# Products of ones between the chunk products of the first image, and a chunk product moved ahead of a projection

**Profiler page.** How to read it: one execution, slowest core, us unless ns; L and a number is a source line. 1 busy time by engine, 2 the same in 40 slices (tenths; PEclk the granted TensorE clock), 3 DMA queues, 4 the chain that set the end, 5 groups by cost and what they waited for, 6 DMA issues and landing times.

```text
span 187.0 us, 3069 instructions
## 1 busy us (share of the span) xinstructions
PE 175.5 (94%) x1140; PEld 91.6 (49%) x1140; DVE 127.5 (68%) x191; ACT 114.5 (61%) x180; POOL 142.6 (76%) x85
## 2 busy tenths in 40 slices
PE   7976989898999999999999999999999999989992
PEld 7843445444444554447544644556443744444432
DVE  3369566577665976679666976597767956619863
ACT  3586476687765694848486786669464546156601
POOL 4178669898799978998999979997999799960000
PEclk9996599999999999999999999999999999999999
DMA  5550000000000010000000010001000100001002
GB/s 124 183 226 0 0 4 0 2 2 5 0 0 0 2 60 2 0 4 26 32 0 0 5 58 0 4 2 56 0 4 0 38 23 0 2 2 56 4 25 87
DMA packets 3262, 4.84 MB, mean 26 GB/s; under 512 B 704, under 2 KB 1328, under 8 KB 3248
## 3 DMA queue, kind: packets, MB, share of 16 engines
q1 hardware_dynamic: 3248, 4.65, 7.2%
HBM read 2.49 MB, written 2.10 MB: 25 GB/s over the span
## 4 chain that ended last, share of the span: by engine, by line
PE 76%; DVE 12%; POOL 4%; ACT 3%; issue 2%; DMA 1%; SPq 0%; DVEq 0%; POOLq 0%; ACTq 0%
PE attn L791 27%; PE scores L736 21%; PE wide L714 9%; DVE chunk_max L537 8%; POOL prob_sum L290 4%; PE scores L701 3%; PE misc L808 3%; PE scores L814 3%; PE misc L799 2%; PE scores L707 2%; ACT probs L410 2%; DVE den_T L549 1%; DMA max_rows<-max_T 1%; PE attn L701 1%; DVE y_out L679 1%
## 5 line engine op out<-in xcount | busy, mean ns | idle before, releaser
L290 POOL TENSOR_TENSOR prob_sum<-prob_sum,probs 128x1024 f32<-128x1024 f32 x42 | 101.2, 2409 | 5.6 <-POOL prob_sum L290 0.5
L537 DVE TENSOR_REDUCE chunk_max<-wide 128x1 fp32r<-128x1024 f32 x60 | 73.1, 1219 | 34.5 <-PE wide L714 33.9
L410 ACT ACTIVATE probs<-scores 128x1024 f32<-128x1024 f32 x64 | 62.7, 1023 | 29.6 <-PE scores L736 28.4
L791 PE MATMUL attn<-probs,values 128*64 128x512 f32 x256 | 62.0, 605 | 0.0
L714 PE MATMUL wide<-k_hi,q_hi 64*128 64x512 f32 x120 | 29.9, 494 | 3.2 <-DVE chunk_max L537 2.7
L736 PE MATMUL scores<-q_hi,key_hi 64*128 64x512 f32 x128 | 27.9, 430 | 1.1 <-ACT probs L410 0.6
L791 PEld LDWEIGHTS attn<-probs,values 128*64 128x64 f32 x256 | 15.5, 136 | 26.1 <-issue 21.4
L736 PE MATMUL scores<-q_lo,key_hi 64*128 64x512 f32 x128 | 25.7, 395 | 0.0
L736 PE MATMUL scores<-q_hi,key_lo 64*128 64x512 f32 x128 | 25.6, 393 | 0.0
L714 PEld LDWEIGHTS wide<-k_hi,q_hi 64*128 64x128 f32 x120 | 11.5, 187 | 26.2 <-DVE chunk_max L537 20.7
L290 POOL TENSOR_TENSOR prob_sum<-probs 128x1024 f32<-128x1024 f32 x7 | 16.7, 2382 | 7.8 <-ACT probs L410 7.8
(11 more groups left out here) (117 smaller groups left out, 177.1 us busy)
## 6 DMA issues: line engine op xcount, KB each, us to landing
x_T<-in_x_turned_dram SPq DMA_DIRECT2D x8, 256.0 KB, 7.0
out_dram<-y_out SPq DMA_DIRECT2D x7, 256.0 KB, 2.0
out_dram<-y_out SPq DMA_DIRECT2D x2, 128.0 KB, 1.7
max_rows<-max_T SPq DMA_DIRECT2D x14, 4.0 KB
packed<-in_packed_dram SPq DMA_DIRECT2D x1, 192.0 KB, 3.7
packed<-in_packed_dram SPq DMA_DIRECT2D x1, 130.5 KB, 2.7
bp_all<-in_bp_dram SPq DMA_DIRECT2D x1, 32.0 KB, 4.9
beta_all<-in_beta_dram SPq DMA_DIRECT2D x1, 32.0 KB, 6.6
```

The source lines that it names most:

```text
L290: nc.gpsimd.tensor_tensor(prob_sum[b % 2][:, :], so_far[:, :], probs[i][:, :], ALU.add).then_inc(sum_done, 1)
L410: nc.scalar.activation(probs[i][:, :], scores[flip_of(b, i)][:, :], ACT.Exp, scale=SCALE).then_inc(exp_done, 1)
L537: nc.vector.reduce_max(chunk_max[:, p, j:j + 1], made_in[:, :], AX.X).then_inc(max_done, 1)
L791: product = nc.tensor.matmul(attn[x_half * C:(x_half + 1) * C, :], values[b][:, t * C:(t + 1) * C], probs[i][:, x_half * HALF:(x_half + 1) ...
```

**Timings so far.**

| | us |
|---|---|
| median of 3 runs | 189.81 (189.64 to 190.11) |
| profiled execution, its own time | 188.76 |
| its span, first to last instruction | 187.0 |
| PE busy | 175.5 (94%) |
| POOL busy | 142.6 (76%) |
| DVE busy | 127.5 (68%) |
| ACT busy | 114.5 (61%) |
| mean granted TensorE clock | 0.98 |

**Computes.**

```python
xn = group_norm(x, gamma, beta)                    # 8 groups of 8 channels
xf = xn.reshape(B, N, C)                           # B = 8, N = 1024, C = 64
q, k, v = xf @ wq + bq, xf @ wk + bk, xf @ wv + bv
attn = softmax(einsum('bnc,bmc->bnm', q, k) * C ** -0.5)
out = einsum('bnm,bmc->bnc', attn, v) @ wp + bp
return xf + out
```

**Modification.** On PE, four groups of four products of ones stand between chunks 2 and 3, 3 and 4, 4 and 5, and 5 and 6 of image 0. They are written to `scores[1]`, so that a wait for `q_first_done` 2, the last ACT read of `scores[1]`, stands ahead of the first. Chunk 7 moves from behind `project_q(1)` to ahead of it. On ACT the last block of `diag_max` moves ahead of both `round_q(1)`, and `round_keys(1)` moves from ahead of the first `exp_tile` to behind the second. On POOL `split_keys(1)` moves from ahead of the first `sum_probs` to behind the fourth.

```diff
@@ gpsimd
-            split_keys(1)
             for b in range(LAST):
                 s, z = b + 2, b + 3
                 for i in range(1, T):
                     sum_probs(b, i)
                     if b == 0 and i == 3:
                         rstd_of(2)
+                    if b == 0 and i == 4:
+                        split_keys(1)
@@ scalar
             sum_turned(2)
-            round_q(1, 0, attn[:, :])
-            round_q(1, 1, misc[:, :])
-            round_keys(1)
             act.wait_ge(consts_loaded, DMA)
             act.wait_ge(max_done, T)
             nc.scalar.activation(diag_max[:, HALF + 3 * P:PIXELS], identity, ACT.Identity,
                                  scale=chunk_max[:, 0, T - 1:T].bitcast(fp32)).then_inc(last_diag_done, 1)
+            round_q(1, 0, attn[:, :])
+            round_q(1, 1, misc[:, :])
...
                 exp_tile(b, 0)
                 exp_tile(b, 1)
+                if b == 0:
+                    round_keys(1)
@@ tensor
             max_chunk(0, 2, scores[0])
+            pe.wait_ge(q_first_done, 2)
+            keep_warm(scores[1], 4)
             pe.wait_ge(max_done, 2)
             max_chunk(0, 3, wide)
+            keep_warm(scores[1], 4)
             pe.wait_ge(q_hi_done, 2)
             pe.wait_ge(max_done, 3)
             max_chunk(0, 4, scores[0])
+            keep_warm(scores[1], 4)
             pe.wait_ge(max_done, 4)
             max_chunk(0, 5, wide)
+            keep_warm(scores[1], 4)
             pe.wait_ge(max_done, 5)
             max_chunk(0, 6, scores[0])
             pe.wait_ge(q_first_done, 2)
             pe.wait_ge(q_first_lo_done, 2)
             pe.wait_ge(key_lo_done, 1)
             score_terms(0, 0, (0, 1, 2), False)
+            pe.wait_ge(max_done, 6)
+            max_chunk(0, 7, wide)
             pe.wait_ge(xn_done, 1)
             pe.wait_ge(bias_out_done, 1)
             pe.wait_ge(values_done, 1)
             project_q(1, (attn[:, :], misc[:, :]))
-            pe.wait_ge(max_done, 6)
-            max_chunk(0, 7, wide)
```

**Predicted.** PE bounds the kernel, its opening slowed by half clock. Opening 1.6 us less, with ones, POOL and later images 0, taken from the 189.81 median: 188.2 us forecast, chance 0.64, range 186.9 to 190.2.

**Effect.** Run time went down by 0.75%.

| | before | changed |
|---|---|---|
| median of 7 executions each, us | 189.74 (189.52 to 190.11) | 188.41 (187.62 to 194.66) |
| ratio, 95% interval | | 0.9925 (0.9901 to 0.9948) |
| second series, with 29 and 12 executions, us | 189.59 | 188.65 |
| ratio there, 95% interval | | 0.9952 (0.9928 to 0.9976) |

The change makes the kernel 0.5 to 0.75% faster. 188.2 had been forecast. The medians are near it, but the opening did not go as the forecast said, and one execution of seven took 194.66 us. All ratios in this document compare only executions within 1.5% of the fastest one of the same kernel, while medians and extremes include every one.

A forecast was written before the change was run, and what follows sets the result against it.

The forecast's parts named there:

- The half clock of 15.8 to 22.6: Opening, PE: the granted clock falls to half, so TensorE runs some 6.8 us at 1.2 GHz.
- The rival of no change: Opening: timed executions never lose the clock, or lose it with the ones too; 189.8 us, chance 0.11.
- So I cost the groups at nothing: PE between chunks 2 to 6: group 0.87 plus chunk 0.23 is 1.10 us, covered by DVE's 1.14 us reduction.
- The spacing of 0.109: PE in mid-stream at full clock: products' instructions start 0.109 us apart, so a group's eight take 0.87 us.
- The bound on the other side: PE's ones: group of 1.30 us from the chain, 1.53 with its chunk; DVE begins chunk 6 1.0 us later.
- The estimate that the prediction worked out from the Trainium skill: PE's ones: fp32 in four passes of some 81 ns makes a group 1.30 us, giving 189.0 us.
- That rival: PE's ones are dearer, 1.30 us a group; 0.8 of 1.8 us is left at the first exponential: 189.0, chance 0.13.
- chunk 7, ACT's order and POOL: Opening: chunk 7 reduced 2.1 us sooner, first exponential 1.8 sooner, image 1's chunk 1 1.6 sooner; POOL costs 0.
- the two `round_q(1)` are queued behind this wait: ACT: behind the last block's wait for the eighth maximum, they take 0.58 and 0.68 us and end at 22.2.
- The slower rival: The clock falls later, as PE's work thins: 2.5 us more less 1.6 gained, 190.7 us; chance 0.12.
- the new thin stretch: PE from 20.75 to 24.1: two subtractions and one chunk, records of about 1.3 us in 3.35.

The follow-up runs named there:

- the order alone: The changed kernel without the four groups of ones, only the moves on PE, ACT and POOL: ratio 1.001 to the kernel before.
- two products: The changed kernel with two products of ones in each group instead of four: ratio 0.9906 to the kernel before, opening 31.84 us.
- two products, old order: The kernel before with four groups of two products of ones added and none of the moves on PE, ACT and POOL: ratio 0.9925.
- two, q first: The changed kernel with groups of two and both `round_q(1)` ahead of the last `diag_max` block again: ratios 0.9862 and, repeated, 0.9917.
- one product: The changed kernel with groups of one and both `round_q(1)` ahead of the last `diag_max` block again: ratio 0.9951.

**Why the prediction was right, and where it was wrong.**

**Right: what bounds the opening.** The half clock of 15.8 to 22.6 was the cost, and ones between the chunks remove it in most executions. The rival of no change had two conditions. That the executions timed before do not lose the clock is refuted: none of the 73 in the later series has a mean clock above 0.991. That the ones do not hold it is refuted by the row of 12 to 20, for this profile and for the 21 of 31 executions with four products that kept the clock. The passing on of the gain was right too: in all rows of the table the opening follows the first reduction of image 1, to a few hundredths.

**Wrong: "So I cost the groups at nothing".** The step that failed is the size of the ones. I took 0.87 us for a group and 0.23 for the chunk, 1.10 in all; measured were 1.09 and 0.43, 1.52. The spacing of 0.109, counted in mid-stream, was right: two more products, four instructions, cost 0.44 in the runs, 0.11 each. What it left out stands at the two places where one form of product follows the other, some 0.2 in each group and 0.2 in each chunk. The bound on the other side, 1.53 a step, came out true, though from two terms that were both off: 1.30 and 0.23 against 1.09 and 0.43. Its 1.30 was read where the clock was first granted only at 5.6 us, and the same eight instructions took 1.09 in the profile of the order alone, where it was granted at 4.2. Its mechanism came as written: DVE idle ahead of chunks 5 and 6, and the eighth reduction 1.0 us late (9.05 against 8.06 with two products). The estimate that the prediction worked out from the Trainium skill (TensorE: Matmul & The Clock Gate, section Back-to-back issue gap), 1.30 for a group, is about as far above the measured 1.09 as mine was below it. That rival's time, 189.0, is 0.6 above the first median and 0.35 above the second, which is nearer than the forecast's 0.45 below it.

**Right by luck: the number.** By the profiles alone the change gives 0.66 in the opening, which would have put the median at 189.1; the medians moved by 1.33 and 0.94. The profiled execution of before was a good one, 188.76 at a mean clock of 0.98, while many timed ones stood at 0.973 and took 189.5 to 190.8. The timed executions had more half clock to win back than the one I read: of the 73, the 22 with a mean clock of 0.973 have a median of 190.0 us, the 44 with 0.977 to 0.982 one of 189.4. That this is all of the difference was not tested.

**Right: chunk 7, ACT's order and POOL, as times.** With two products, whose step of 1.06 is near the 1.10 that I had assumed for four, all came where forecast: eighth reduction 8.06 (8.07), first exponential at 22.08 (22.15), opening 1.63 shorter (1.6), span 185.4. But their worth was mixed up. Once the clock is full, all of the new order is worth 0.18 (32.02 to 31.84). It is made of a loss and a gain: of "the two `round_q(1)` are queued behind this wait" I saw the delay of the exponential and did not ask what the old place would give, 0.39; and chunk 7 ahead of the projection, with `round_keys(1)` out of the way of the last block, is worth 0.57 (32.02 to 31.45). These two were not tried apart. By the profile of "two products, old order" most of it would be `round_keys(1)`: the eighth reduction is only 0.18 later than with chunk 7 moved, but ACT's block starts 0.72 after its end (20.90 to 21.62), behind `round_keys(1)`, which had waited for POOL until 21.10.

**The slower rival, a fall in the new thin stretch from 20.75 to 24.1:** the held profile shows none, and the lost one had its fall long before. Nor was the fall at 15.8 in the kernel before one long idle gap of PE: a chunk came every 1.14 us there. Three of the twelve executions in the second series did lose the clock somewhere, two of them with a mean of 0.991 and 189.5 and 189.7 us; where, no profile shows. What the record also has is a loss of another kind. The profile on record, windows and timeline:

```profile
4.26:7.67 3.41, 3.39 (x29) 2.86 (x28) 0.61 (x4) 1.72 (x6) 0.56 (x1) 1.00 0.36 116
...
15.00:20.00 5.00, 5.00 (x20) 3.86 (x18) 3.19 (x4) 3.23 (x8) 3.57 (x6) 0.50 0.02 3
20.00:24.70 4.70, 4.70 (x18) 3.51 (x18) 2.26 (x2) 0.00 (x0) 0.40 (x1) 0.50 0.00 0
```

```profile
18.08 2.08 PE L816 MATMUL scores<-ones 128*128 128x128 f32 x8
20.09 0.79 PE L716 MATMUL scores<-k_hi,q_hi 64*128 64x512 f32 x2
```

```profile
20.93 1.23 DVE L539 TENSOR_REDUCE chunk_max<-scores 128x1 fp32r<-128x1024 f32 x1 [1.51 <-PE scores L716]
23.66 1.23 DVE L539 TENSOR_REDUCE chunk_max<-wide 128x1 fp32r<-128x1024 f32 x1 [1.51 <-PE wide L716]
```

The clock was granted, taken back at 7.7 before the new ones come, and stayed half to 24.7. At half clock a group takes 2.0 us, the step is 2.73 (20.93 to 23.66; with two products 1.87, in the first profile of "two, q first"), and the opening 50.65 - 13.35 = 37.30. Of the changed kernel's 19 executions two took 194.7 with a mean clock of 0.953. The kernel before has been seen in it once too, with the same mean clock of 0.953 at 190.85, only 1.3 over its median: I take it that this is because it has no ones between its chunks, but there is no profile of that execution. With two products such executions took 192.7 and 193.6. Ones that are free at full clock, as two are, are the path at half clock.

**What to carry to other kernels.**

Filler work that holds a clock has a price in the place where it stands: measure the step of filler and real work together, at full and at half clock, and use the least filler that holds the clock, since here two products and the new order shortened the opening by 1.6 us and four gave back 1.0 of it. Look at how many executions keep the clock beside the ratio, which mixes them. Price each part of a change alone: here one part gave nearly all, and another cost 0.4 us inside an order that gained 0.2. And compare from an event inside the program rather than from the start of the span, if the start itself wanders by some tenths.

**What was not expected of the hardware.**

- PE was busy without a gap from 15 to 24.7 us with ones and chunks, and the granted clock stayed 0.50 all that time; at the start of the same execution ones alone stood under a clock that was granted at 4.3 us. Why it was taken back at 7.7 is open: another kernel with the same instructions up to there, and the clock granted at 4.2, kept it to 14.4.
- The first reduction of image 0 starts anywhere from 10.87 to 11.75 us with the same instructions ahead of it, depending on when the clock is first granted (4.1 to 6.7 us). That is a spread of 0.9 us between profiles whose clock was not taken back before 14 us.
- One transfer of row maxima took 2.97 us in the profile of the order alone, where 1.75 is the length of a later one, and PE's tile behind it, due at about 84.8, started at 86.0:

```profile
82.99 2.97 DMA max_rows<-max_T
85.96 0.04 issue
86.00 1.42 PE scores L738 x8
```

That profile's gain of the opening, 0.45 us, is gone from its span of 187.0 for this reason, so its opening says more than its span. The same transfer took 3.12 and 3.10 us in the two profiles of "two, q first" and in none of the others. In the second its tile started about 1.3 us late, and the span is 185.9, longer than the 185.4 of two products, though the opening is 0.39 shorter. Whether the earlier start brings this on is open; the kernel with one product has the same order on ACT and its transfer was not late.
